# A four-layer graph network on one core: nodes laid on lanes by every fourth, layer 1's result kept transposed

**Profiler page.** One profiled execution on the slowest core, in us unless ns is written; L12 is line 12 of the kernel. 1 busy time (PEld: TensorE's weight loads), 2 busy tenths in 40 slices (PEclk: granted clock), 3 DMA queues, 4 the chain that ended last, 5 costly groups with the idle time before them and its releaser, 6 DMA issues.

```text
span 1027.6 us, 8156 instructions
## 1 busy us (share of the span) xinstructions
PE 962.6 (94%) x2659; PEld 460.1 (45%) x2659; DVE 757.2 (74%) x1107; ACT 220.3 (21%) x789; POOL 190.4 (19%) x134
## 2 busy tenths in 40 slices
PE   3749999999999999999999999999957999999995
PEld 1324444444444555454554444444423444444442
DVE  2357988889977766777767777777777977777771
ACT  0145546645611111111011000000024211101101
POOL 4485787768400000000000000000000000000000
PEclk9879999999999999999999999999979999999998
DMA  9999999989899988888988999999980699989800
GB/s 217 311 289 311 305 303 273 316 253 295 252 328 293 284 282 261 272 256 272 292 260 272 301 310 314 308 299 293 311 274 1 219 350 308 295 284 284 283 2 21
DMA packets 159802, 273.71 MB, mean 266 GB/s; under 512 B 6000, under 2 KB 38800, under 8 KB 159760
## 3 DMA queue, kind: packets, MB, share of 16 engines
q1 hardware_dynamic: 81888, 137.38, 44.4%
q10 hardware_dynamic: 77280, 135.28, 41.5%
q0 software_dynamic: 592, 0.54, 0.2%
HBM read 271.07 MB, written 2.10 MB: 266 GB/s over the span
## 4 chain that ended last, share of the span: by engine, by line
PE 87%; ACTq 6%; DVE 4%; ACT 2%; issue 1%; DVEq 0%
PE agg L690 80%; ACTq L208 3%; PE y L764 2%; ACTq L225 2%; ACT projected L342 1%; DVE turned L530 1%; ACTq L219 1%; PE y_own L731 1%; PE y_own L780 1%; PE y L762 1%; DVE stats L575 1%; PE own_turned L719 1%; PE agg L706 1%; ACT normed_t L414 0%; DVE new L646 0%
## 5 line engine op out<-in xcount | busy, mean ns | idle before, releaser
L530 DVE STREAM_TRANSPOSE turned<-raw 128x1024 f32<-128x1024 f32 x512 | 623.6, 1235 | 232.0 <-PE agg L690 189.5
L690 PE MATMUL agg<-turned,odd 128*128 128x512 f32 x1024 | 451.7, 595 | 13.2 <-ACT odd L379 13.2
L690 PEld LDWEIGHTS agg<-turned,odd 128*128 128x128 f32 x1024 | 190.5, 191 | 235.6 <-issue 213.4
L690 PE MATMUL agg<-turned,even 128*128 128x512 f32 x512 | 230.7, 608 | 21.3 <-DVE turned L530 20.2
L690 PE MATMUL agg<-turned,projected 128*128 128x512 f32 x512 | 220.4, 592 | 0.0
L690 PEld LDWEIGHTS agg<-turned,even 128*128 128x128 f32 x512 | 98.5, 196 | 141.4 <-issue 120.8
L295 POOL TENSOR_TENSOR projected<-raw 128x1024 f32<-128x1024 f32 x64 | 148.9, 2361 | 67.2 <-ACT projected L342 52.7
L690 PEld LDWEIGHTS agg<-turned,projected 128*128 128x128 f32 x512 | 97.0, 190 | 121.0 <-issue 121.0
L342 ACT ACTIVATE projected<-projected 128x256 f32<-128x256 f32 x256 | 102.4, 402 | 8.9 <-issue 8.8
L373 ACT ACTIVATE std<-var_eps 128x4 f32<-128x4 f32 x32 | 6.6, 205 | 230.6 <-DVE var_eps L582 230.4
L342 ACT ACTIVATION_READ_ACCUMULATOR projected<-projected 128x1 f32 x256 | 47.9, 187 | 0.0
(11 more groups left out here) (82 smaller groups left out, 315.7 us busy)
## 6 DMA issues: line engine op xcount, KB each, us to landing
raw<-in_adj SPq DMA_DIRECT2D x118, 1024.0 KB, 13.7
raw<-in_adj ACTq DMA_DIRECT2D x118, 1024.0 KB, 14.9
raw<-in_adj SPq DMA_DIRECT2D x16, 512.0 KB, 13.8
raw<-in_adj ACTq DMA_DIRECT2D x16, 512.0 KB, 15.0
raw<-in_adj SPq DMA_DIRECT2D x8, 256.0 KB, 9.8
raw<-in_adj ACTq DMA_DIRECT2D x8, 256.0 KB, 11.2
out<-even SPq DMA_DIRECT2D x32, 64.0 KB, 13.9
even<-in_x SPq DMA_DIRECT2D x16, 64.0 KB, 8.7
```

The source lines that it names most:

```text
L530: nc.vector.transpose(turned[:, p % TURNED_RING].rearrange("p b (g r) -> p g b r", g=GROUPS), squares,).then_inc(pair_turned, 1)
L690: last = nc.tensor.matmul(agg[:, k % 2, :], operand_of(layer)[:, at, :], turned[:, p % TURNED_RING, b, :], start=n == 0 and b == 0, stop=n ...
```

**Starting point.**

- time, median of 3 runs: 1031.03 us (1027.4 to 1034.24)
- the profiled execution's own time: 1029.36 us
- its span: 1027.6 us
- TensorE (PE) busy: 962.6 us (94%)
- VectorE (DVE) busy: 757.2 us (74%)
- ScalarE (ACT) busy: 220.3 us (21%)
- GpSimd (POOL) busy: 190.4 us (19%)
- read from HBM: 271.07 MB, 266 GB/s over the span
- DMA packets: 159802, of them 6000 under 512 B

**Computes.**

```python
deg = adj.sum(1)
# layer 1 (DEGREE): beta is the self loop of each node
x = layernorm(x + (1 / (deg + beta))[:, None] * (adj @ x + beta[:, None] * x) @ kernel + bias)
# layer 2 (CONCAT)
x = layernorm(x + maximum(concatenate([x, adj @ x]) @ W.T + b, 0))
# layer 3 (BATCHNORM): statistics over all nodes
h = adj @ (x @ W) + b
h = gamma * (h - h.mean(0)) * rsqrt(h.var(0) + eps) + shift
x = layernorm(x + where(h >= 0, h, 0.2 * h))
# layer 4 (SAGE)
x = layernorm(x + x @ W_self + (adj @ x / clip(deg, 1)) @ W_neigh)
```

**Patch.**

1. Nodes lie on lanes by every fourth of 128: block `s` of a group holds the nodes `4 j + s` instead of `32 s + j`. x then comes in rows of four nodes (2 KB), the transposes read every fourth column of the slab, and `adj` is loaded with every fourth row.
2. Layer 1's self loop is added by VectorE to the diagonal of the turned blocks; the diagonal products and GpSimd's diagonals are gone. For this chunk 0 takes its second slab first.
3. The transposed output of layer 2 is kept (`even_t`, in place of `even`). In the hand-over ScalarE scales with a leaky activation (Prelu), GpSimd adds the residual in transposed form, the sum is flipped, and statistics and norm read it straight from PSUM. Layer 4's own product uses this un-normed transposed sum with a centred weight, scaled by each row's `rstd` afterwards; its own flips are gone.
4. The first slab comes in two halves instead of four pieces, the first slab's halves each ahead of half of that part's x; constants are loaded by SyncE instead of GpSimd.

```diff
 def pair_blocks(k, n):
-    t, i = divmod(n, SLAB_PAIRS)
-    if k == 0 and t == 0:
-        piece, two = divmod(i, 2)
-        return t, [(P * piece + QUAD * s, BLOCK_SET * s + piece) for s in (2 * two, 2 * two + 1)]
-    if SLABS * k + t <= HALVED:
+    t, i = slab_part(k, n // SLAB_PAIRS), n % SLAB_PAIRS
+    if SLABS * k + n // SLAB_PAIRS <= HALVED:
         h, s = divmod(i, BLOCK_SET)
     else:
         s, h = divmod(i, 2)
-    return t, [(P * b + QUAD * s, BLOCK_SET * (BLOCK_SET * t + s) + b) for b in (2 * h, 2 * h + 1)]
+    return s, [(b, BLOCK_SET * (BLOCK_SET * t + s) + b) for b in (2 * h, 2 * h + 1)]
...
-    adj_slabs = adj.rearrange("(a g s r) (t q f) -> a s t q r g f", a=SLABS, g=GROUPS, r=QUAD, t=SLABS, q=QUADRANTS)
-    x_by_columns = x.rearrange("(a q b s j) d -> a b q j s d", a=SLABS, q=QUADRANTS, b=BLOCK_SET, j=QUAD)
+    adj_slabs = adj.rearrange("(a g r s) (t q f) -> a s t q r g f", a=SLABS, g=GROUPS, r=QUAD, t=SLABS, q=QUADRANTS)
+    x_by_lane = x.rearrange("(a q b j s) d -> a q j b (s d)", a=SLABS, q=QUADRANTS, b=BLOCK_SET, j=QUAD)
...
 # VectorE, turn
-                held = raw[:, i % RAW_RING, :, :]
-                if g - f == QUAD:
-                    squares = held[:, :, f:f + 2 * QUAD].rearrange("p g (b j) -> p g b j", b=2)
-                else:
-                    squares = held.rearrange("p g (b v) -> p g b v", b=BLOCK_SET)[
-                        :, :, f // P:f // P + 2, f % P:f % P + QUAD]
-                nc.vector.transpose(turned[:, p % TURNED_RING].rearrange("p b (g r) -> p g b r", g=GROUPS), squares,
-                                    ).then_inc(pair_turned, 1)
+                squares = raw[:, i % RAW_RING].rearrange("p g (b j s) -> p g b j s", b=BLOCK_SET, s=BLOCK_SET)[
+                    :, :, window:window + 2, :, s]
+                done = nc.vector.transpose(turned[:, p % TURNED_RING].rearrange("p b (g r) -> p g b r", g=GROUPS), squares)
+                own = [b for b, at in enumerate((first, second)) if layer == DEGREE and at // BLOCK_SET == c]
+                if own:
+                    step(done)
...
+                for b in own:
+                    at = (first, second)[b]
+                    crossing = turned[:, p % TURNED_RING, b].rearrange("p (q b r) -> p b q r", q=QUADRANTS, b=BLOCK_SET)[
+                        :, at % BLOCK_SET]
+                    done = nc.vector.scalar_tensor_tensor(out=crossing, in0=placed_ident, scalar=loop_rows[:, x_block(at):x_block(at) + 1],
+                                                          in1=crossing, op0=ALU.mult, op1=ALU.add)
+                done.then_inc(pair_turned, 1)
...
 # TensorE
-            def add_loops(c):
-                into = agg[:, c % 2, :].rearrange("p (q b j) -> p b q j", q=QUADRANTS, b=BLOCK_SET)
-                pe.wait_ge(diagonal_made, c + 1)
-                for b in range(BLOCK_SET):
-                    last = nc.tensor.matmul(into[:, b], even[:, BLOCK_SET * c + b, :],
-                                            diagonal[:, b, :].rearrange("p (q j) -> p q j", q=QUADRANTS),
-                                            start=False, stop=False)
-                last.then_inc(loops_added, 1)
...
             def flip_products(m):
-                pe.wait_ge(leaky_done, m + 1)
...
+                pe.wait_ge(residual_added, m + 1)
...
                     if n == OWN_AT:
-                        if layer == DEGREE:
-                            add_loops(c)
-                        elif layer != BATCHNORM:
-                            flip_own(layer, c)
+                        if layer == CONCAT:
+                            flip_own(c)
...
 # GpSimd, ScalarE and VectorE in the hand-over
+            for m in range(CHUNKS):
+                pool.wait_ge(leaky_done, m + 1)
+                nc.gpsimd.tensor_tensor(even_t[:, m, :], even_t[:, m, :], normed_t[:, m % 2, :],
+                                        ALU.add).then_inc(residual_added, 1)
...
-                nc.scalar.activation(normed_t[:, m % 2, :], products[:, m, :], ACT.Identity, scale=bn_scale[:, 0:1],
-                                     bias=bn_shift[:, 0:1]).then_inc(scaled, 1)
+                nc.scalar.activation(normed_t[:, m % 2, :], products[:, m, :], ACT.Prelu, scale=bn_scale[:, 0:1],
+                                     bias=bn_shift[:, 0:1], alpha=SLOPE).then_inc(leaky_done, 1)
...
-            for m in range(CHUNKS):
-                e = CHUNKS * BATCHNORM + m
-                add_residual(m)
-                statistics(e)
-                variances(e)
-                if m + 2 < CHUNKS:
-                    leaky(m + 2)
-                factors(e)
+            turn(SAGE, 0, TURNED_RING - 1)
+            for m in range(CHUNKS):
+                dve.wait_ge(rows_flipped, m + 1)
+                statistics(BATCHNORM, m)
+                variances(BATCHNORM, m)
                 if m:
                     turn(SAGE, 0, TURNED_RING + m - 1)
+                factors(BATCHNORM, m)
```

More of the change, by code:

```diff
@@ L22 @@
 HALF = WIDTH // 2
-PIECES = 4
 HALVED = 4
@@ L28 @@
 LOAD = 16 * QUADRANTS
-LOOPS = 16 * 9
-CONSTANTS = 16 * 9
+LOOPS = 16 * SLABS * QUADRANTS
+CONSTANTS = 16 * 10
 EPS = 1e-5
@@ L150, in chunk_blocks, with x_chunk @@
             return slice(BLOCK_SET * c, BLOCK_SET * (c + 1))
+        def x_chunk(c):
+            a, s = divmod(c, BLOCK_SET)
+            return slice(BLOCK_SET * BLOCK_SET * a + s, BLOCK_SET * BLOCK_SET * (a + 1), BLOCK_SET)
         def lanes(q):
@@ L156, in columns @@
             return slice(P * b, P * (b + 1))
-        piece_loaded = [sem(f"piece_loaded_{i}") for i in range(PIECES)]
         slab_loaded = [sem(f"slab_loaded_{i}") for i in range(RAW_RING)]
-        half_loaded = [sem(f"half_loaded_{i}") for i in range(1, HALVED + 1)]
-        x_loaded = [[sem(f"x_loaded_{a}_{b}") for b in range(BLOCK_SET)] for a in range(SLABS)]
+        half_loaded = [sem(f"half_loaded_{i}") for i in range(HALVED + 1)]
+        x_loaded = [[sem(f"x_loaded_{a}_{h}") for h in range(2)] for a in range(SLABS)]
         loops_loaded, constants_loaded = sem("loops_loaded"), sem("constants_loaded")
@@ L185, in y_count, with scale_of, unnormed @@
             return CHUNKS * (layer - (layer == SAGE)) + c + 1
-        def own_count(layer, c):
-            return (0 if layer == CONCAT else CHUNKS) + c + 1
+        def scale_of(layer, c):
+            return self_rstd[:, chunk_blocks(c)] if layer == BATCHNORM else rstd[:, (CHUNKS * layer + c) % 2, :]
+        def unnormed(layer, c):
+            if layer == BATCHNORM:
+                return row_banks[c % len(row_banks)].rearrange("p (b d) -> p b d", b=BLOCK_SET)
+            return new[:, (CHUNKS * layer + c) % 2, :, :]
         def free_slab(engine, i):
@@ L199, in load_slab @@
             a, s = divmod(k % CHUNKS, BLOCK_SET)
+            part = slab_part(k, t)
             if i <= HALVED:
@@ L202, in load_slab @@
                     half = slice(HALF * h, HALF * (h + 1))
[L203 to L206, removed]
+                    loaded = slab_loaded[i % RAW_RING] if h else half_loaded[i]
                     for q in quadrants:
-                        engine.dma_start(raw[lanes(q), i % RAW_RING, :, half], adj_slabs[a, s, t, q][:, :, half],
+                        engine.dma_start(raw[lanes(q), i % RAW_RING, :, half], adj_slabs[a, s, part, q][:, :, half],
@@ L209, in load_slab @@
                                          ).then_inc(loaded, 16)
+                    if k == 0:
+                        load_x(engine, part, h, quadrants)
             else:
                 for q in quadrants:
-                    engine.dma_start(raw[lanes(q), i % RAW_RING, :, :], adj_slabs[a, s, t, q],
+                    engine.dma_start(raw[lanes(q), i % RAW_RING, :, :], adj_slabs[a, s, part, q],
                                      ).then_inc(slab_loaded[i % RAW_RING], 16)
[L215 to L221, removed]
@@ L223, in load_x @@
-        def load_x(engine, a, b, quadrants):
-            for q in quadrants:
[L225 to L231, removed]
-            else:
-                if i <= HALVED:
-                    engine.wait_ge(half_loaded[i - 1], LOAD)
-                engine.wait_ge(slab_loaded[i % RAW_RING], LOAD * (i // RAW_RING + (i % RAW_RING > 0)))
+        def load_x(engine, a, h, quadrants):
+            for q in quadrants:
+                engine.dma_start(x_rows[lanes(q), a, 2 * h:2 * h + 2, :], x_by_lane[a, q][:, 2 * h:2 * h + 2, :],
+                                 ).then_inc(x_loaded[a][h], 16)
@@ L237, in _, with half_slab, whole_slab @@
+        def half_slab(engine, i):
+            engine.wait_ge(half_loaded[i], LOAD)
+        def whole_slab(engine, i):
+            if i <= HALVED:
+                half_slab(engine, i)
+            engine.wait_ge(slab_loaded[i % RAW_RING], LOAD * (i // RAW_RING + 1))
         @block.sync
@@ L243, in store, with load_constants @@
                     sp.dma_start(out_by_chunk[a, s, q], even[lanes(q), chunk_blocks(c), :]).then_inc(stored, 16)
```

(165 more changed lines are left out.)

81 lines of the change are left out of this document (35 added, 46 removed).

**Predicted.** TensorE was taken as the bound outside the start and the layer 3 to 4 hand-over, where VectorE binds. Gains of 8 + 5 + 11 = 24 us, 21 booked, gave 1010 us, range 996 to 1042.

**Outcome.** The edit cost 12.4% of the run time.

The changed kernel takes 1158.43 us (1158.14 to 1159.2, 4 runs) against 1030.91 us before on the same chip: 1.1239 times as long, interval 1.1201 to 1.1276. It is slower by 12%.

What follows compares the result with a forecast made beforehand.

Steps and rivals of the forecast that it cites:

- main line: Outside the start and hand-over: work taken off TensorE is won in full, as long as VectorE keeps its pace.
- strongest rival: Transposes reading every fourth column, 16 bytes apart, take twice 1235 ns; kernel ends near 1400 us; slower reading 25 in 100.
- The sum of the gains: Whole kernel: 8 + 5 + 11 = 24 us saved, of which 21 were booked.
- start, up to the first weights: Start: about 3 us from x in 2 KB packets, taken back by about 3 for the coarser first load.
- rest of layer 1 (diagonal products gone): Layer 1: the diagonal products vanish from TensorE, 8.4 us, entered in the sum as 8.
- hand-over: Layer 3 to layer 4, bound by VectorE: 13 us over eight chunks, less about 2, gives 11 us.
- rest of layer 4 (own flips gone): Layer 4: its half of the flips of a chunk's own rows vanishes, 4.8 of 9.6 us, entered as 5.
- 4.2 was forecast: Hand-over: one chunk takes some 4.2 us instead of 5.80, near TensorE's own share of about 4.0.
- the forecast's 13 us: Hand-over: gain over eight chunks from the leaky step and residual addition leaving VectorE, before the loss of about 2.
- a loss of 2 for GpSimd's addition: Hand-over: about 2 us lost to GpSimd's new addition ahead of the first flip.
- 3 us from 2 KB packets: Start: transfers reach only 225 GB/s with full queues; x in 2 KB packets should give about 3 us.
- 3 us for the coarser load: Start: the coarser first load takes back about 3 us.

**Why the prediction was wrong.**

**The main cause: the transposes read elements 16 bytes apart.** The prediction's main line was that work taken off TensorE is won in full as long as VectorE keeps its pace, with 1235 ns for a transpose as in the kernel before. That condition failed. The 512 transposes went from 1235 to 2005 ns each; their busy time grew by 368 us (623.6 to 991.2), on an engine that had 757 us of work in a span of 1028. VectorE's 1114 us then set the end, at 1158 us. With adjacent columns read in the changed kernel, and nothing else altered, a transpose took 1234 ns and the kernel 997.6 us; with every fourth column read in the old kernel alone, 2002 ns and 1174.3 us. In a chunk of layer 3, where VectorE does almost nothing else, the balance is plain: in the timeline of the changed kernel (start us, length us, engine, line, operation) 13 transposes without a gap take 24.78 us, 1.91 us each, so sixteen take 30.5 us, against 27.5 us for the chunk's products (64 pieces in 27.47 us).

```profile
688.31 24.78 DVE L540 STREAM_TRANSPOSE turned<-raw 128x1024 f32<-128x1024 f32 x13
713.00 0.68 DVE L572 BATCH_NORM_STATS2 bn_stats<-agg 128x6 f32<-128x512 f32 x1
```

**The rival was named, but priced too high and left outside the range.** The prediction's strongest rival had this mechanism, with transposes twice as long and an end near 1400 us, and gave slower reading 25 in 100. The factor measured was 2005 / 1235 = 1.62. One outcome doesn't show that 25 in 100 was wrong, but the range, 996 to 1042 us, held nothing of a rival with a quarter of the chances. More to the point, no row of the profile before has a transpose that reads at any other distance than one element, so nothing there spoke for the 1235 ns that the sum rested on. The margin could be read: a pair's products take 1.72 us, so a transpose may grow by less than half a microsecond, less the other VectorE work of the chunk, before it sets the pace. On the question that decided the outcome the profile had no evidence, and a range that narrow was not justified.

**The mechanism shows as a step.** The changed kernel was also run with transposes that read at other distances. Every second column (8 bytes apart): 1235 ns, 999.3 us. Every fourth (16 bytes): 2005 ns, 1158.4 us. Every eighth (32 bytes): 2017 ns, 1163.0 us. This fits a cost that is there once no two elements of a run share a 16-byte piece, and then stays; no distance between 8 and 16 bytes was run, so that the edge is the piece of 16 bytes is argued and not shown. The Trainium skill (SBUF — State Buffer, section Door 1: The DMA port swizzle) says that at least two hits in a 16-byte line are needed to hide the latency of an access; these three distances agree with it, with two elements in 16 bytes at the first (1235 ns) and one at the others (2005 and 2017 ns).

**The sum of the gains was near in size, but not in its terms, so that is partly luck.** It had 24 us; with adjacent reads in the changed kernel the span is 1027.6 - 996.6 = 31.0 us shorter than that of the kernel before. Like points in the chains of waits show where the changed kernel with adjacent reads leads. First the kernel before, then the changed kernel with adjacent reads (start us, length us, engine, tile, line, instructions):

```profile
76.11 2.08 PE y L764 x8
...
316.63 15.45 PE agg L690 x36
...
812.60 18.89 PE agg L690 x44
```

```profile
60.16 1.42 PE y L760 x8
...
181.87 27.47 PE agg L696 x64
210.68 27.47 PE agg L696 x64
...
297.98 15.45 PE agg L696 x36
...
784.72 22.32 PE agg L696 x52
```

The points are the weights of chunk 0 in layer 1, the products behind the first weights in layer 2, and those behind the first weights in layer 4 (in its second chunk). The lead is 16.0 us at the first, 18.7 at the second, 27.9 at the third and 31.0 at the end. So:

| part | forecast | measured |
|---|---|---|
| start, up to the first weights | 0 | 16.0 |
| rest of layer 1 (diagonal products gone) | 8 | 2.7 |
| hand-over | 11 | 9.2 |
| rest of layer 4 (own flips gone) | 5 | 3.1 |

- Layer 1: a steady chunk fell to 28.81 us (181.87 to 210.68), from 29.70, the distance between like points of the chain before (137.45 to 167.15). That is 0.9 us each, where 8 us over eight chunks is 1.0. But the two chunks between 91.05 and 152.07 us took 30.5 us each: TensorE waited 1.42 us for the row sums at 119.5, and right behind that wait its granted clock was 0.68 (121.4 to 124 us) and 0.78 (124 to 128 us), so for part of that time at the lower of its two levels, 1.2 GHz. Chunk 0 counts at the start.
- Hand-over (the transposed tile that is kept for it is layer 2's output, not layer 1's as the title has it): with adjacent reads a steady step, from one transpose to the next in the timeline, takes 4.32 us instead of 5.80; 4.2 was forecast. But the forecast's 13 us took eight steps of 5.80 us, and between its transposes the kernel before has only four of them (769.14 to 792.34): its last two are 4.50 and 4.49 us, because VectorE's leaky step runs two chunks ahead and none is left to do there. The first transpose from the timeline of the kernel before, its last ones from the chain of the kernel before, and the timeline of the changed kernel with adjacent reads:

```profile
769.14 1.25 DVE L530 STREAM_TRANSPOSE turned<-raw 128x1024 f32<-128x1024 f32 x1 [0.96 <-PE agg L690]
```

```profile
792.34 1.24 DVE turned L530
796.84 1.24 DVE turned L530
801.33 2.37 DVE turned L530 x2
```

```profile
747.98 1.25 DVE L540 STREAM_TRANSPOSE turned<-raw 128x1024 f32<-128x1024 f32 x1 [3.34 <-PE agg L696]
...
751.39 1.24 DVE L540 STREAM_TRANSPOSE turned<-raw 128x1024 f32<-128x1024 f32 x1
...
755.71 1.24 DVE L540 STREAM_TRANSPOSE turned<-raw 128x1024 f32<-128x1024 f32 x1
...
772.07 1.24 DVE L540 STREAM_TRANSPOSE turned<-raw 128x1024 f32<-128x1024 f32 x1
```

From the first of these seven transposes to the last it is 32.2 us before and 24.1 us with adjacent reads, a gain of 8.1. The other 1.1 us of the row lie ahead of them and behind them, where the forecast had booked a loss of 2 for GpSimd's addition.

- Layer 4: a chunk fell from 29.69 us (812.60 to 842.29 in the chain before) to 29.26 (784.72 to 813.98), 0.43 each over the seven chunks of this row. By their busy time the four flips of a chunk were worth 0.60, but in the timeline of the kernel before they start at 861.01 us and the next product at 861.45: only 0.44 us of the 0.60 is theirs alone.

- Start: the forecast let 3 us from 2 KB packets cancel with 3 us for the coarser load; neither was worked out from a row. With x in 512-byte rows again and adjacent reads the kernel took 999.9 us against 997.6, which is not clear of noise, and the first weights began at 60.85 us, so the packets bring little of the lead. With the coarser load the first product began 0.9 us later (12.28 us against 11.39). The prediction had no term for what did bring the lead. It shows on ScalarE, which sums the rows of chunk 0 only after it has issued three slabs of loads. Its first wait, in the kernel before and then in the changed kernel with adjacent reads (engine, line, what it waited for: us, times, longest):

```profile
ACT L427 <- issue: 47.4, 1, 47.4
```

```profile
ACT L351 <- issue: 33.5, 1, 33.5
```

ScalarE got through its loads 14 us earlier. TensorE no longer waited 6.0 us for the row sums of chunk 0, and its wait for that chunk's result behind them fell from 7.8 to 3.4 us: from the end of the chunk's products to the first weights it was 14.9 us before (61.26 to 76.11) and is 4.0 with adjacent reads (56.20 to 60.16), 10.9 of the 16.0 us. In the first 30 us the transfers moved 306 GB/s instead of 225, and still 295 with x in small rows. Which part of the new start does it (halves of the first slab in place of quarters, the constants on another queue, no flip of the self loops) was not separated, so the cause of this lead stays open.

**What to carry to other kernels.**

An instruction's mean time holds for its access pattern, not only for its shape: when a change alters the distance at which an engine reads, the old row is no price for the new instruction, and the first thing to work out is how far it may grow before its engine becomes the bound. Here VectorE's transposes read fp32 at 4 and 8 bytes' distance alike and needed 62 to 63% more time at 16 or 32 bytes, so reading every second element cost nothing that could be measured and reading every fourth turned a 3% gain into a 12% loss. A rival without evidence either way and with a quarter of the chances belongs inside the range. Contiguous packets for one 2 MB input are a poor trade against a strided read of a 64 MB matrix that passes four times: the packets were worth about 2 us, which is not clear of noise, and the reads cost 161.

**What was not expected of the hardware.**

The step is sharp and flat: 1235 ns at 8 bytes, 2005 at 16, 2017 at 32 for transposes of 1024 elements per lane, about 0.75 ns more for each element (770 / 1024). And no dependence on what else uses the memory shows here: a single transpose in the hand-over, with the transfers at 0.37 of their time, is 2.04 us long, and back to back in layer 3, at 0.80, they follow one another every 1.91 us.
